# Two row tiles of a batch normalised behind its second activation tile

**Profiler page.** One profiled execution on the slowest core, in us unless ns is written; L12 is line 12 of the kernel. 1 busy time (PEld: TensorE's weight loads), 2 busy tenths in 40 slices (PEclk: granted clock), 3 DMA queues, 4 the chain that ended last, 5 costly groups with the idle time before them and its releaser, 6 DMA issues.

```text
span 2397.9 us, 30742 instructions
## 1 busy us (share of the span) xinstructions
PE 2346.4 (98%) x10436; PEld 1923.5 (80%) x10436; DVE 1511.4 (63%) x2750; ACT 946.2 (39%) x1532; POOL 498.6 (21%) x573
## 2 busy tenths in 40 slices
PE   8899999999999999999999999999999999999997
PEld 6578888888888888788888888888788888888886
DVE  6779999989999998667777767776541221122121
ACT  4544444444444445343443443433432222223221
POOL 1121112212111120233333333342110110011011
PEclk9999999999999999999999999999999999999999
DMA  6801111111111112254354453444331221221011
GB/s 215 274 28 59 62 52 43 43 43 43 58 62 52 43 43 106 88 159 141 123 172 126 136 173 111 160 139 158 110 61 29 53 34 23 48 53 17 19 18 18
DMA packets 140380, 203.25 MB, mean 85 GB/s; under 512 B 17920, under 2 KB 59368, under 8 KB 140318
## 3 DMA queue, kind: packets, MB, share of 16 engines
q1 hardware_dynamic: 130590, 177.21, 24.1%
q0 software_dynamic: 9728, 25.24, 4.5%
HBM read 111.85 MB, written 66.27 MB: 74 GB/s over the span
## 4 chain that ended last, share of the span: by engine, by line
PE 85%; DVE 4%; ACT 3%; issue 2%; DMA 0%; POOL 0%; ACTq 0%; SPq 0%; POOLq 0%; DVEq 0%
PE ffn_acc L836 41%; PE ffn_up L227 39%; PE ffn_side L227 4%; DVE a_ta L1219 1%; PE ffn_side L860 1%; DVE a_tb L1215 1%; ACT a_zs L1098 1%; ACT tokens L1091 1%; DVE ffn_xTl L901 1%; ACT ffn_up L870 0%; ACT ffn_xTh L882 0%; PE ffn_side L1471 0%; DVE spectra_raw L1414 0%; DMA a_zn<-zlo 0%; ACT ffn_hidh L876 0%
## 5 line engine op out<-in xcount | busy, mean ns | idle before, releaser
L836 PE MATMUL ffn_acc<-weights,ffn_hidh 128*128 128x512 f32 x2552 | 868.1, 391 | 0.0
L887 DVE TENSOR_TENSOR ffn_hidl<-ffn_up,ffn_hidh 128x512 fp32r<-128x512 f32 x384 | 263.6, 687 | 734.6 <-ACT ffn_hidh L876 734.4
L836 PEld LDWEIGHTS ffn_acc<-weights,ffn_hidh 128*128 128x128 f32 x2552 | 480.0, 188 | 98.7
L227 PE MATMUL ffn_up<-ffn_xTh,spectra 128*128 128x512 f32 x1536 | 516.6, 390 | 2.7 <-DVE ffn_hidl L887 2.0
L227 PE MATMUL ffn_up<-ffn_xTh,weights 128*128 128x512 f32 x1536 | 516.7, 390 | 0.0
L876 ACT ACTIVATE ffn_hidh<-ffn_up 128x512 fp32r<-128x512 f32 x384 | 230.1, 599 | 614.2 <-PE ffn_acc L836 611.1
L836 PE MATMUL ffn_acc<-weights,ffn_hidl 128*128 128x512 f32 x1024 | 399.3, 390 | 0.0
L227 PE MATMUL ffn_up<-ffn_xTl,spectra 128*128 128x512 f32 x1024 | 398.5, 389 | 0.0
L227 PEld LDWEIGHTS ffn_up<-ffn_xTh,weights 128*128 128x128 f32 x1536 | 289.5, 188 | 61.6
L227 PEld LDWEIGHTS ffn_up<-ffn_xTh,spectra 128*128 128x128 f32 x1536 | 287.2, 188 | 63.1 <-DVE ffn_hidl L887 2.9
L1219 DVE TENSOR_TENSOR a_ta<-a_ta,a_tb 128x512 f32<-128x512 f32 x288 | 228.7, 794 | 2.2
(11 more groups left out here) (170 smaller groups left out, 2600.8 us busy)
## 6 DMA issues: line engine op xcount, KB each, us to landing
y_mid<-tokens SPq DMA_DIRECT2D x32, 512.0 KB, 3.0
tokens<-y_mid SPq DMA_DIRECT2D x16, 1024.0 KB, 8.6
b_x<-in_x SPq DMA_DIRECT2D x16, 1024.0 KB, 5.6
out<-rk_u SPq DMA_DIRECT2D x16, 1024.0 KB, 4.3
tokens<-in_x SPq DMA_DIRECT2D x30, 512.0 KB, 7.2
weights_raw<-y_mid SPq DMA_DIRECT2D x56, 256.0 KB, 9.7
weights_raw<-weights_raw SPq DMA_DIRECT2D x224, 64.0 KB, 3.6
tokens<-rows_by_rank SPq DMA_DIRECT2D x24, 256.0 KB, 4.3
```

The source lines that it names most:

```text
L227: op = pe.matmul(out, a, b, start=(n == 0), stop=(last and n == len(pairs) - 1))
L836: last = pe.matmul(self.acc[t][:, :], a, b, start=(f == 0 and n == 0), stop=(f == self.nf - 1 and n == 2), skip_group_check=True)
L887: self.nc.vector.tensor_tensor(self.hid[1][:, f % 2, :], self.up[f % 2][:, :], self.hid[0][:, f % 2, :].bitcast(F32), ALU.subtract)\
```

**Starting point.**

- time, median of 3: 2401.04 us (2400.11 to 2403.96)
- profiled execution, its own time: 2399.63 us
- its span: 2397.9 us
- TensorE (PE) busy: 2346.4 us, 98% of the span
- VectorE (DVE) busy: 1511.4 us, 63%; 47.7 us of each 52.5 us from 436.50 to 594.00
- ScalarE (ACT) busy: 946.2 us, 39%; 23.9 us of each 52.5 us there
- chain that ended last: PE 85%, DVE 4%, ACT 3%, issue 2%
- multiply L1215, add L1219 on DVE, mean: 683 ns of 128x512, 794 ns of 128x512
- bias addition L1058 on POOL (GpSimd), mean: 1575 ns of 128x512

**Reference program.**

```python
xn = _layernorm(x)                                   # the outer one
fz = rfft(_layernorm(ctx @ W_in + b_in) * g_ln + beta_ln)
dcwhz = irfft(rfft(window * h) * fz)[idx]            # convolution, every second row
xr = silu((_layernorm(xn) * g1 + be1) @ W1a + b1a) @ W1b + b1b + xn
y = xr * dcwhz                                       # y then goes through a second FFN
```

**Patch.**

`normalise` of row tiles 2 and 3 of batch b+1 stood at the end of batch b in ScalarE's program, ahead of everything of batch b+1. It now stands in batch b+1 itself, behind the activation and high copy of hidden tile 1. Batch 0's four tiles are normalised ahead of the loop as before.

```diff
@@ -1137,6 +1137,9 @@
                 if f == 0:
                     z_copy(b, 2, first)
                     z_copy(b, 3, first)
+                if f == 1 and not first:
+                    normalise(b, par, 2)
+                    normalise(b, par, 3)
                 if f in (2, 3, 4, 6):
                     product_hi(b, par, (2, 3, 4, 6).index(f), first)
                 if f == 6 and last:
@@ -1165,9 +1168,6 @@
                 z_copy(b + 1, 0)
                 z_copy(b + 1, 1)
             product_hi(b, par, 5, first)
-            if not last:
-                normalise(b + 1, 1 - par, 2)
-                normalise(b + 1, 1 - par, 3)
 
         batches_loop(act, body)
```

**After the run.** Change in run time: -0.45%.

| | before | after |
|---|---|---|
| time, median of 5 | 2401.83 us (2400.11 to 2403.96) | 2391.34 us (2388.60 to 2393.55) |
| ratio, 95% interval | | 0.9955 [0.9945, 0.9965] |
| profiled execution, its own time | 2399.63 us | 2391.34 us |
| its span | 2397.9 us | 2389.6 us |
| one batch of the first stage, median | 52.47 us | 51.79 us |

The last row is the step from batch to batch of the first spectrum matmul's start in the timeline of PE (L1305, 117x512), from batch 1 on.

A forecast was written before the change was run, and what follows sets the result against it. TensorE was taken to bound the first stage; removing its 0.56 us gap at 15 batch boundaries saves 8.4 us, giving 2392.6 us, between 2389.5 and 2396.2.

The forecast's parts named there:

- The order on ScalarE: At batch boundaries: tile 0's activation starts 1.2 us earlier, copies end near 494.0, the low half is in time by half a microsecond.
- The free place: Ahead of tile 2's activation: the pair of normalisations, about 1.4 us, fits ScalarE's idle 4.70 us and costs nothing there.
- The size of the gap: At TensorE's wait for the spectrum copies: the whole gap of 0.79 - 0.23 = 0.56 us goes, 15 times, 8.4 us.
- VectorE absorbs the faster pace, no new wait of more than a fraction: First stage: VectorE has 47.7 us of work per 52.5 us batch, so no new TensorE wait worth more than a fraction.
- The rival by which it could have been slower: Around tile 1: moved GpSimd additions delay its low half, TensorE waits 1 us in 15 batches, about 2407 us; slower: 0.04.

**Why the prediction was right, and where its terms were off.**

**The main cause.** TensorE sets the time of the first stage, and at each of 15 batch boundaries it stood still for ScalarE's copies of the context spectrum, which free the PSUM tiles that its inverse transform writes. ScalarE was late because two normalisations, 1.51 us, stood in its program ahead of the new batch's first activation, though their results are wanted only at the end of that batch. With the two moved behind the activation and high copy of the batch's second hidden tile, the copies ended 0.77 us before TensorE used their tiles, the 15 waits of 0.4 us vanished from the trace, a batch went from 52.47 to 51.79 us, and the kernel from 2401.83 to 2391.34 us (ratio 0.9955 [0.9945, 0.9965]). Timed beside two further kernels, the kernel before took 2401.6 us. With the same two activations put back into the changed kernel as idle work at the old place, it took 2404.4 us. With the normalisations left in place and the copies moved forward past one other operation, it took 2392.4 us. So ScalarE's delay of the copies is both enough to make the loss and needed for it.

**The order on ScalarE: right.** Forecast: tile 0 activated 1.2 us earlier against TensorE's work, the copies in time, the low half of the last product in time by half a microsecond. Measured: tile 0 activated 0.20 instead of 1.43 us behind the spectrum matmuls, 1.23 us earlier; copies that end 0.77 us and a low half that ends 492.68 - 492.19 = 0.49 us before the inverse transform starts.

**The free place: right.** The pair was to fit into 4.70 us of idle time ahead of tile 2's activation. It does; 2.74 us of idle time are left there.

**The size of the gap: too small.** Forecast 0.56 us for each of 15 batches, 8.4 us, and 2392.6 us. Measured 0.68 us in the median batch and 9.88 us over the 15 boundaries of the profiled executions. The term counted only the late start of the first inverse matmul; it left out that the first two behind the wait then took 0.56 us by starts instead of 0.45. Counting 0.4 us, the idle time that the view of waits names, would have missed even more: that view counts from the end of the last matmul, 0.39 us behind its start, where the next would have started 0.23 us behind it. The gain is best read from the starts of one kind of matmul in successive batches. That the time came out within 1.3 us of the forecast is in part luck: the stage's end gave back 0.98 of the 1.5 us that the term was short.

**VectorE absorbs the faster pace, no new wait of more than a fraction: right in the batches; at the stage's end one wait grew by 0.9 us, and not by the pace.** From 180 to 900 us VectorE waited 53.2 us for ScalarE before and 31.3 after: these recurring waits took up the faster pace and the stretch told below, and no boundary between two batches shows a wait on TensorE. But at the end of the stage one wait that was there before grew from 0.87 to 1.81 us. The timelines of after (three rows) and before (three rows) there, with GpSimd's additions taken one by one:

```profile
962.50 1.27 POOL L1544 TENSOR_TENSOR tokens<-tokens,spectra_raw 128x512 f32<-128x512 f32 x1
962.60 1.72 DVE L1176 TENSOR_TENSOR a_prl<-a_ta,a_prh 128x512 fp32r<-128x512 f32 x1 [0.16 <-DVE tokens L1182]
...
964.37 0.74 PE L227 MATMUL ffn_side<-a_prh,tables 128*128 128x512 f32 x2 [1.81 <-DVE a_prl L1176]
```

```profile
970.62 0.73 DVE L1176 TENSOR_TENSOR a_prl<-a_ta,a_prh 128x512 fp32r<-128x512 f32 x1 [0.16 <-DVE tokens L1182]
970.75 1.75 POOL L1544 TENSOR_TENSOR tokens<-tokens,spectra_raw 128x512 f32<-128x512 f32 x1
...
971.41 0.73 PE L227 MATMUL ffn_side<-a_prh,tables 128*128 128x512 f32 x2 [0.87 <-DVE a_prl L1176]
```

The low half that TensorE waits for took 1.72 us instead of 0.73. After, it started 0.10 us behind the third of GpSimd's additions for the next stage and ended 964.32 - 963.77 = 0.55 us behind that addition's end; before, it started 0.13 us ahead of the third. The faster pace is not the reason: with the normalisations left in place and only GpSimd's additions in the batches delayed, a batch took 52.47 us and this wait was 1.8 us too; with the copies moved forward a batch took 51.87 us and it was 0.8 us. It goes with GpSimd's start. Of the six kernels profiled here, in the four with a wait of 1.8 or 1.9 us the additions for the next stage began 0.01 to 0.07 us behind the first of VectorE's sums ahead of that low half; in the two with 0.8 and 0.9 us they began 0.20 and 0.28 us behind it. What shifts that start was not isolated.

**The rival by which it could have been slower: its mechanism was there, its price was not.** It said that GpSimd's additions move along, stretch VectorE's work around tile 1 and make tile 1's low half late for TensorE, for about 2407 us (its terms, 2401.04 - 8.4 + 15, give 2407.6). After the change, at one boundary:

```profile
494.52 2.38 DVE L1215 TENSOR_TENSOR a_tb<-spectra_raw,a_zs 128x512 f32<-128x512 f32 x2
...
494.95 3.10 POOL L1058 TENSOR_TENSOR tokens<-tokens,a_b 128x512 f32<-128x512 f32 x2 [15.78 <-ACT tokens L1091]
...
496.82 1.77 DVE L1219 TENSOR_TENSOR a_ta<-a_ta,a_tb 128x512 f32<-128x512 f32 x1
...
499.84 0.68 DVE L887 TENSOR_TENSOR ffn_hidl<-ffn_up,ffn_hidh 128x512 fp32r<-128x512 f32 x1
...
500.84 0.62 PE L227 MATMUL ffn_up<-ffn_xTh,weights 128*128 128x512 f32 x2
```

Two multiplications take 2.38 us instead of 1.29 and an addition 1.77 instead of 0.69, 2.2 us in all, while GpSimd adds. Tile 1's low half ends at 499.84 + 0.68 = 500.52. The first matmuls that may not start without it, those of tile 3's product, which overwrite the `ffn_up` tile that it is formed from, start at 500.84 without a wait: 0.32 us to spare. Before, it ended at 501.51 and they started at 503.62, 2.1 us later:

```profile
500.83 0.68 DVE L887 TENSOR_TENSOR ffn_hidl<-ffn_up,ffn_hidh 128x512 fp32r<-128x512 f32 x1
...
503.62 0.62 PE L227 MATMUL ffn_up<-ffn_xTh,weights 128*128 128x512 f32 x2
```

With the additions left out of the changed kernel a batch took 51.77 us against 51.79, so the stretch costs almost nothing yet; it has eaten most of the slack.

**GpSimd's additions as the source of the gain: ruled out.** With the normalisations at their old place and only the additions delayed, VectorE's multiplications were as short as after the change (1.29 us) and the kernel took 2401.1 us, ratio 0.9996 [0.9987, 1.0005].

**What to carry to other kernels.**

An engine that is 60% idle can still hold up the one that sets the time: look at what its program has ahead of the instruction that a recurring wait names, and move work whose result is wanted late behind it, into idle time that the same timeline shows. Price such a wait by the period between successive batches, not by the idle time in the view of waits (0.68 against 0.4 us here). Moved work takes its followers along: check what the next engine's operations collide with at the new place, and how much slack is left there.

**What the runs showed of the hardware.**

A VectorE operation of two SBUF inputs (128x512) took 0.69 us alone and up to 1.80 us beside a GpSimd addition of the same size; with the additions left out, the same operations were back at 0.69. VectorE's sums with one input from PSUM kept their length in the changed kernel: four took 2.48 us with no addition beside them (from 488.81) and 2.48 us at the stage's end (from 959.97), while GpSimd was adding (from 960.00).

The length follows the addition. In the changed kernel all 63 operations of two SBUF inputs that started while an addition ran, up to the stage's end, ended 0.55 us behind the end of that addition. One of them, here 496.90 against 496.35:

```profile
494.95 1.40 POOL L1058 TENSOR_TENSOR tokens<-tokens,a_b 128x512 f32<-128x512 f32 x1 [15.78 <-ACT tokens L1091]
495.12 1.78 DVE L1215 TENSOR_TENSOR a_tb<-spectra_raw,a_zs 128x512 f32<-128x512 f32 x1
```

So an operation that starts just before an addition ends loses nothing to speak of: the low half at 493.60 in the kernel before met the last 0.14 us of one (492.44 to 493.74) and took 0.69 us.

The Trainium skill, "SBUF — State Buffer", section "Who interferes with whom", states that a VectorE instruction with two SBUF inputs contends with a GpSimd instruction that reads SBUF, and one with at most one SBUF input, outside the two-port modes, does not. The traces agree: 1.77 against 0.69 us for the first kind, 2.48 us for four both times for the second.
